# Router, routing values and the first gates of a mixture-of-experts kernel on 8 cores

## The diff under test

The router's three matmuls for each half of the tokens become two: the hi tokens are multiplied once with both parts of the router's weights side by side (32 columns), and the lo tokens with the hi part are added to the first 16 columns. VectorE adds the two halves of the result itself. The logits `lg`, the exponentials `ex` and a reciprocal `inv` move from SBUF to columns 64 to 159 of the router's PSUM bank. The residue of pair 3 goes from VectorE to GpSimd. In a gate, the first matmul waits only for the hi weights, and the third for the residue; the first gate of all waits for the hi tokens, and before its second matmul for the lo tokens. ScalarE's exponential and the bias products wait for a later point of the routing.

```diff
--- before.py
+++ after.py
@@ -22,7 +22,7 @@
 AHEAD = 3
 LONE = 3
 OWN_LAG, CROSS_LAG = 2, 4
-DVE_LO = (1, 3)
+DVE_LO = (1,)
 EXTRA = (10, 12, 14)
 WARM_UP, WARM_MID, WARM_END = 10, 0, 2
 
@@ -89,9 +89,9 @@
         warm = sb("warm", [P, P])
         rt_raw = sb("rt_raw", [P, E])
         rt2 = sb("rt2", [P, 2, E], F32R)
-        lg = sb("lg", [P, CH, E])
+
+        lg, ex, inv = (misc[:, (2 + i) * CH * E:(3 + i) * CH * E].rearrange("p (j e) -> p j e", e=E) for i in range(3))
         lr = sb("lr", [P, CH, E])
-        ex = sb("ex", [P, CH, E])
         ea = sb("ea", [P, CH, E])
         top8 = sb("top8", [P, CH, TOP_K])
         rsum = sb("rsum", [P, 2, CH])
@@ -233,24 +233,25 @@
 
         @block.tensor
         def _(pe):
-            def product(dst, hi, lo, pair):
-
-                nc.tensor.matmul(dst, hi, pair[:, 0, :], start=True, stop=False)
-                nc.tensor.matmul(dst, hi, pair[:, 1, :], start=False, stop=False)
-                return nc.tensor.matmul(dst, lo, pair[:, 0, :], start=False, stop=True)
-
             def split(dst, n, k):
                 w = n % W_RING
                 for b in range(2):
-                    last = product(dst[:, b * T:(b + 1) * T], w_hi[:, w, k, b, :], w_lo[:, w, k, b, :], x2)
+                    out, hi, lo = dst[:, b * T:(b + 1) * T], w_hi[:, w, k, b, :], w_lo[:, w, k, b, :]
+                    nc.tensor.matmul(out, hi, x2[:, 0, :], start=True, stop=False)
+                    if n == 0 and k == 0 and b == 0:
+                        pe.wait_ge(s_xlo, CH)
+                    nc.tensor.matmul(out, hi, x2[:, 1, :], start=False, stop=False)
+                    if k == 0 and b == 0:
+                        wait_lo(pe, n, 1)
+                    last = nc.tensor.matmul(out, lo, x2[:, 0, :], start=False, stop=True)
                 return last
 
             def gate(n):
                 if n >= GATE_RING:
                     pe.wait_ge(s_silu, n - GATE_RING + 1)
                 if n == 0:
-                    pe.wait_ge(s_xlo, CH)
-                wait_lo(pe, n, 1)
+                    pe.wait_ge(s_xhi, CH)
+                pe.wait_ge(s_whi, hi_count(n) - len(pieces(n)) + 1)
                 split(gate_ps[n % GATE_RING], n, 0).then_inc(s_gate, 1)
 
             def up(n):
@@ -302,11 +303,13 @@
             def router():
                 pe.wait_ge(s_rt, 1)
                 for j in range(CH):
-                    last = product(misc[:, j * E:(j + 1) * E], x2[:, 0, half(j)], x2[:, 1, half(j)], rt2)
+                    parts = misc[:, 2 * j * E:2 * (j + 1) * E]
+                    nc.tensor.matmul(parts, x2[:, 0, half(j)], rt2.rearrange("p s e -> p (s e)"), start=True, stop=False)
+                    last = nc.tensor.matmul(parts[:, 0:E], x2[:, 1, half(j)], rt2[:, 0, :], start=False, stop=True)
                 last.then_inc(s_logit, 1)
 
             def bias_products():
-                pe.wait_ge(s_lmax, 1)
+                pe.wait_ge(s_dense, 1)
                 pe.wait_ge(s_cols, 16)
                 nc.tensor.matmul(misc[:, 0:2 * D], nb_col.broadcast_to([P, P]), wqk_raw, start=True, stop=True)
                 nc.tensor.matmul(misc[:, 2 * D:2 * D + 1], wvT, nb_col, start=True, stop=True).then_inc(s_bias, 1)
@@ -431,8 +434,8 @@
             for c in range(1, AHEAD):
                 split_hi(c)
             silu(0)
-            act.wait_ge(s_lmax, 1)
-            nc.scalar.activation(ex[:, :, :], ea[:, :, :], ACT.Silu).then_inc(s_lexp, 1)
+            act.wait_ge(s_lmax, 2)
+            nc.scalar.activation(ex, ea[:, :, :], ACT.Silu).then_inc(s_lexp, 1)
             for n in range(PAIRS):
                 if n > 0:
                     silu(n)
@@ -567,28 +570,31 @@
 
             def routing():
                 dve.wait_ge(s_logit, 1)
-                logits = misc[:, 0:CH * E].rearrange("p (j e) -> p j e", e=E)
-                for j in range(CH):
-                    nc.vector.max(top8[:, j, :], logits[:, j, :])
-                step(nc.vector.tensor_copy(lg[:, :, :], logits))
-
-                nc.vector.scalar_tensor_tensor(out=ea[:, :, :], in0=logits, scalar=-1.0,
+                parts = misc[:, 0:2 * CH * E].rearrange("p (j s e) -> p j s e", s=2, e=E)
+                step(nc.vector.tensor_copy(lr[:, :, :], parts[:, :, 0, :]))
+                step(nc.vector.tensor_tensor(lg, lr[:, :, :], parts[:, :, 1, :], ALU.add))
+                for j in range(CH):
+                    last = nc.vector.max(top8[:, j, :], lg[:, j, :])
+                step(last)
+
+                nc.vector.scalar_tensor_tensor(out=ea[:, :, :], in0=lg, scalar=-1.0,
                                                in1=top8[:, :, 0:1].broadcast_to([P, CH, E]),
                                                op0=ALU.add, op1=ALU.subtract).then_inc(s_lmax, 1)
                 for j in range(CH):
                     last = nc.vector.match_replace(lr[:, j, :], top8[:, j, :], lg[:, j, :], NEG)
                 step(last)
-                step(nc.vector.tensor_tensor(lr[:, :, :], lr[:, :, :], lg[:, :, :], ALU.not_equal))
+
+                nc.vector.tensor_tensor(lr[:, :, :], lr[:, :, :], lg, ALU.not_equal).then_inc(s_lmax, 1)
                 hidden(0)
                 dve.wait_ge(s_lexp, 1)
-                dve.wait_ge(s_lmax, 1)
-                step(nc.vector.tensor_tensor(ea[:, :, :], ea[:, :, :], ex[:, :, :], ALU.subtract))
-                nc.vector.tensor_tensor(lr[:, :, :], ex[:, :, :], lr[:, :, :], ALU.mult)
-                step(nc.vector.reciprocal(ea[:, :, :], ea[:, :, :]))
-                step(nc.vector.tensor_tensor(ex[:, :, :], lr[:, :, :], ea[:, :, :], ALU.mult))
-                step(nc.vector.tensor_reduce(rsum[:, 0, :], ex[:, :, :], AX_X, ALU.add))
+                dve.wait_ge(s_lmax, 2)
+                step(nc.vector.tensor_tensor(ea[:, :, :], ea[:, :, :], ex, ALU.subtract))
+                nc.vector.tensor_tensor(lr[:, :, :], ex, lr[:, :, :], ALU.mult)
+                step(nc.vector.reciprocal(inv, ea[:, :, :]))
+                step(nc.vector.tensor_tensor(ex, lr[:, :, :], inv, ALU.mult))
+                step(nc.vector.tensor_reduce(rsum[:, 0, :], ex, AX_X, ALU.add))
                 step(nc.vector.reciprocal(rsum[:, 1, :], rsum[:, 0, :]))
-                nc.vector.tensor_tensor(dense[:, :, :], ex[:, :, :],
+                nc.vector.tensor_tensor(dense[:, :, :], ex,
                                         rsum[:, 1, :].unsqueeze(2).broadcast_to([P, CH, E]), ALU.mult
                                         ).then_inc(s_dense, 1)
```

## What the kernel has to compute

```python
x = layernorm_without_affine(x)                  # x: (4, 512, 128), eps 1e-5
# attention branch (one head, over channels, per batch row)
h = layernorm(x) * norm_w + norm_b
q, k, v = split(h @ qkv_w.T + qkv_b)
w = softmax(einsum('ncq,nck->nqk', q, k / sqrt(512)), axis=2)
s = einsum('nqk,nck->ncq', w, v) @ proj_w.T + proj_b + x
# mixture of experts: E = 16, F = 352, TOP_K = 8
logits = x @ router_w.T                          # (tokens, 16)
topk_vals, topk_idx = top_k(logits, 8)
dense_w = zeros(tokens, 16).at[topk_idx].add(softmax(topk_vals))
hid = silu(x @ gate_w[e].T) * (x @ up_w[e].T)    # each expert e
ffn = sum_e dense_w[:, e] * (hid @ down_w[e].T)
return x_in + s * silu(ffn)
```

## The kernel as it stood

| | before |
|---|---|
| median of 3 runs | 70.24 us (70.0 to 70.26) |
| the profiled execution's own time | 70.04 us |
| its span, slowest core | 68.3 us (cores 67.5 to 68.3) |
| TensorE matmuls busy | 63.1 us (92%) |
| VectorE / ScalarE / GpSimd busy | 43.0 / 29.8 / 38.8 us |
| chain that ended last | TensorE 76%, DMA 8%, VectorE 8% |
| granted TensorE clock | 0.996 to 1.0 on all cores |

### Profiler output for the unedited kernel

One profiled execution on the slowest core, in us unless ns is written; L12 is line 12 of the kernel. 1 busy time (PEld: TensorE's weight loads), 2 busy tenths in 40 slices (PEclk: granted clock), 3 DMA queues, 4 the chain that ended last, 5 costly groups with the idle time before them and its releaser, 6 DMA issues.

```text
span 68.3 us, 1457 instructions; the slowest of 8 cores (67.5 to 68.3 us)
## 1 busy us (share of the span) xinstructions
PE 63.1 (92%) x508; PEld 61.3 (90%) x508; DVE 43.0 (63%) x122; ACT 29.8 (44%) x61; POOL 38.8 (57%) x45
## 2 busy tenths in 40 slices
PE   3995999899999999999999999999999999999920
PEld 3994999799999999999989988999998999999910
DVE  1146899996644659668996666786999544340330
ACT  0706466692463276326834823475333335030110
POOL 5144361599535087989960998179406789808000
PEclk9999999999999999999999999999999999999999
DMA  0858999999988999999982000000000000000011
GB/s 0 170 113 229 259 332 292 288 349 298 158 101 253 290 333 353 328 337 355 345 315 102 5 0 0 0 0 0 10 0 0 5 0 10 0 0 0 0 38 38
DMA packets 5015, 9.74 MB, mean 143 GB/s; under 512 B 656, under 2 KB 2192, under 8 KB 5008
## 3 DMA queue, kind: packets, MB, share of 16 engines
q1 hardware_dynamic: 4720, 9.57, 47.2%
q10 hardware_dynamic: 288, 0.07, 0.5%
HBM read 9.51 MB, written 0.13 MB: 141 GB/s over the span
## 4 chain that ended last, share of the span: by engine, by line
PE 76%; DMA 8%; DVE 8%; issue 2%; SPq 2%; ACT 1%
PE psum L271 20%; PE psum L238 15%; PE psum L239 13%; PE psum L240 13%; PE psum L286 8%; DMA stage<-w_all 8%; DVE w_lo L185 2%; PE psum L334 2%; DVE lr L581 2%; PE psum L352 1%; PE psum L280 1%; PE psum L361 1%; PE psum L311 1%; SPq L216 1%; SPq L217 1%
## 5 line engine op out<-in xcount | busy, mean ns | idle before, releaser
L185 POOL TENSOR_TENSOR w_lo<-stage,w_hi 128x512 fp32r<-128x512 f32 (+1 forms) x21 | 26.0, 1253 | 14.6 <-ACT w_hi L415 14.5
L238 PE MATMUL psum<-x,w_hi 128*128 128x256 f32 x88 | 26.8, 304 | 0.6 <-POOL w_lo L185 0.4
L240 PE MATMUL psum<-x,w_lo 128*128 128x256 f32 x88 | 24.8, 282 | 0.0
L239 PE MATMUL psum<-x,w_hi 128*128 128x256 f32 x88 | 24.8, 282 | 0.0
L545 DVE TENSOR_TENSOR h<-s_buf,psum 128x512 f32<-128x512 f32 x22 | 15.0, 686 | 11.1 <-PE psum L240 9.9
L421 ACT ACTIVATE s_buf<-psum 128x512 f32<-128x512 f32 x22 | 13.1, 596 | 19.5 <-PE psum L240 19.5
L238 PEld LDWEIGHTS psum<-x,w_hi 128*128 128x128 f32 x88 | 16.7, 190 | 1.3 <-DVE x L615 0.5
L271 PE MATMUL psum<-stage,h 128*128 128x128 f32 x128 | 16.9, 275 | 0.0
L239 PEld LDWEIGHTS psum<-x,w_hi 128*128 128x128 f32 x88 | 16.8, 191 | 0.0
L240 PEld LDWEIGHTS psum<-x,w_lo 128*128 128x128 f32 x88 | 16.7, 190 | 0.0
L415 ACT CAST w_hi<-stage 128x512 fp32r<-128x512 f32 (+1 forms) x24 | 13.5, 581 | 6.9 <-DMA stage<-w_all 6.9
(11 more groups left out here) (106 smaller groups left out, 42.9 us busy)
## 6 DMA issues: line engine op xcount, KB each, us to landing
stage<-w_all SPq DMA_DIRECT2D x20, 384.0 KB, 14.9
stage<-w_all SPq DMA_DIRECT2D x2, 256.0 KB, 5.5
col_sb<-columns SPq DMA_DIRECT2D x1, 322.0 KB, 10.2
stage<-w_all SPq DMA_DIRECT2D x2, 128.0 KB, 4.2
x_sb<-x SPq DMA_DIRECT2D x1, 128.0 KB, 10.3
bqk_bc<-bias_row SPq DMA_DIRECT2D x1, 128.0 KB, 12.8
xT_sb<-xT SPq DMA_DIRECT2D x1, 128.0 KB, 14.5
outT<-yT SPq DMA_DIRECT2D x2, 64.0 KB, 1.6
```

The source lines that it names most:

```text
L185: eng.tensor_tensor(cut(w_lo, c % W_RING, piece), cut(stage, c, piece), cut(w_hi, c % W_RING, piece).bitcast(F32), ALU.subtract).then_inc( ...
L238: nc.tensor.matmul(dst, hi, pair[:, 0, :], start=True, stop=False)
L239: nc.tensor.matmul(dst, hi, pair[:, 1, :], start=False, stop=False)
L240: return nc.tensor.matmul(dst, lo, pair[:, 0, :], start=False, stop=True)
```

## A guess before measuring

TensorE was taken to set the time, by when it enters its unbroken stretch from the third pair on. 0.45 us (pair 3's residue) and 0.24 (order at gate 2) gave 0.7 off 70.24: 69.55 us, range 69.2 to 70.1.

## On the chip

About level: a run takes 0.49% less time than it did.

| | before | after |
|---|---|---|
| median | 70.18 us (20 runs, 69.86 to 71.48) | 69.68 us (20 runs, 69.37 to 70.32) |
| profiled execution, its time / span | 70.04 / 68.3 us | 69.37 / 67.6 us |
| VectorE / GpSimd busy | 43.0 / 38.8 us | 41.6 / 39.6 us |

The ratio after to before is 0.9951, with a 95% interval of 0.9928 to 0.9975: 0.49% or 0.34 us faster, a hair short of the "over 0.5%" that the forecast put first. The medians lie 0.5 us apart, in part because the one before holds four disturbed executions, over 1.5% above the fastest, and the ratios in this document leave such ones out. TensorE's timeline after, on the slowest core (start us, us, engine, line, operation), shows where the time went.

What follows compares the result with a forecast made beforehand.

Steps and rivals of the forecast that it cites:

- over 0.5%: Outcome class for the whole kernel: faster by over 0.5%, chance 0.73; within 0.5% had 0.20 and slower 0.07.
- The sum: At gate 3: start at 12.70 us in place of 13.40, 0.7 us less, 0.45 from pair 3's residue and 0.24 from gate 2.
- the residue of pair 3: Before gate 3: on GpSimd it is ready near 12.8 us, not 13.25 on VectorE; with its gap worth 0.45 us.
- The comparison: In VectorE's routing: the comparison of 32 values a partition should fall from 1.07 us to about 0.2 us.
- the bound of 10.9: On VectorE: the first hidden product ends by 10.9 us, in time for up 2, if the comparison shortens.
- the way to slower: Comparison stays 1.07 us: up 2 waits until 11.9, gate 3 starts at 13.56, time 70.4 us; slower had chance 0.07.
- Gate 3: On TensorE: gate 3 starts at 12.70 us in place of 13.40, and finds pair 3's residue there after two products.
- two later terms of the sum: On TensorE after up 2's start at 11.04 us: 0.77 and 0.89 us, ending the first down products at 12.70.
- The order inside the gates: At gate 2: two products of 0.12 us run before the residue is needed; up 2 starts near 11.04, 0.24 us gained.
- The front: At the start: two router products fewer, 0.11 us each, and an earlier first gate bring about 0.4 us, lost at gate 2.

## Review

### Why the prediction was right, and where it was not

- **The time.** Forecast 69.55 us (69.2 to 70.1), measured 69.68, inside the range; but of the forecast 0.7 us, 0.5 were measured by the medians and 0.34 by the ratio of 0.9951. The sum was read from the slowest core, which had the latest gate 3 of the eight; between the two profiled runs the slowest cores differ by 0.7 us and the times by 0.67, but the median core's second down products start only 0.60 us earlier (14.75 to 14.15).
- **The main cause**, as far as the runs show it, is the place of the routing tiles. In the routing, VectorE instructions with two SBUF inputs stood still whenever GpSimd computed a residue; with one operand in PSUM they don't. With the tiles alone put back in SBUF the kernel took 71.15 us in place of 69.68, slower than the kernel before, and on one core three held-up steps took 0.99 to 1.15 us in place of 0.19 to 0.20. Most of these 1.5 us is the price of having the extra residue on GpSimd at the same time: in the kernel before, that residue moved alone cost 1.0 us. With the tiles in PSUM alone, TensorE's gap ahead of gate 3 was closed to 0.07 us or less on all 16 profiled cores; what that is worth in time stays open, since on those two chips (kernel before at 70.8 and 71.0 us) the time came out unchanged.
- **The step that failed: the residue of pair 3.** The forecast gave 0.45 of its 0.7 us to the move to GpSimd. With pair 3 back on VectorE the kernel took 69.61 us (ratio 0.9927): the move brings nothing measurable, since the freed routing leaves VectorE time to have this residue at 12.39 us, before gate 3 asks for it. The move alone made the kernel 1.5% slower: GpSimd's residues then held up two more routing steps, 1.11 and 1.22 us in place of 0.19. Only together with the tiles in PSUM was it harmless, and where pair 3's transfer lands late it costs again: on the chip where the kernel before took 71.0 us, 0.35 us idle in front of gate 3's third product on one core, and a late second group of down products on four of eight.
- **The comparison.** Forecast: 1.07 us falls to about 0.2. Measured: 0.19. The first hidden product ends at 9.84 + 0.68 = 10.52, ahead of the bound of 10.9. But this was used only as a condition for up 2 (the up product of pair 2), and the same wait was not looked for in the other steps with two SBUF inputs. So the way to slower (70.4 us if the comparison stayed long) was too mild: with the tiles in SBUF the time was 71.15 us.
- **Gate 3.** Forecast 12.70 us, measured 12.69 on the slowest core. That they agree so closely is partly luck: up 2 started at 11.16 us and not at 11.04, and two later terms of the sum, 0.77 and 0.89 us, measured 0.72 and 0.81. GpSimd had pair 3's residue at about 12.92 us, not 12.8, in time for the third product at 13.01. And the gap would have closed without the move of this residue.
- **The order inside the gates.** Forecast 0.24 us, all of it at gate 2. There the third product started at 10.58, just behind the residue's end at 10.53, as forecast; over the eight cores the first down products moved from 12.00 to 11.77 us. With the old waits the kernel took 69.90 us against 69.68, so about 0.2 us is this part's, with intervals that overlap. In the traces it gained 0.15 us up to the first down products on the median core, and about 0.3 more at gate 3, where GpSimd has the residue late: a place that the forecast gave it no share of. So it is the second cause beside the tiles' place.
- **The front.** The router's two products fewer and the early first gate were said to be lost again at gate 2. The residue of pair 2 did end at 10.53 us on the slowest core, 0.1 later than before, and held gate 2's third product; no run took the router alone back, so its share isn't known.
- **Not seen at all:** a later stop. On some cores TensorE waits near 29 and 36 us, mostly on those whose later transfers land late. On a chip where the kernel before took 71.01 us, the whole change had a ratio of 0.9992 (0.9948 to 1.0036), with 0.88 us idle at 35.90 us on one of the slowest cores. There TensorE waited for two VectorE instructions that took 2.52 us beside GpSimd's residues, where two of the same form took 0.60 us alone. That such stops take back the gain is argued from these rows and not shown: the interval also allows the full gain.

### What to carry to other kernels

When a small VectorE instruction takes five times its neighbours' time, set its end beside GpSimd's rows before taking its length for work; if the ends agree on several cores, keep one of its two inputs in PSUM, or don't let the engines overlap. Before work is moved to an idle GpSimd, list every VectorE instruction with two SBUF inputs in the stretch where it will run, and every `tensor_scalar` from SBUF to SBUF: each may wait for the whole of a GpSimd instruction. And a start that is freed by 0.6 us is worth that only as far as the next stop: compare the landing of later transfers with the time at which they will now be asked for.

### What the runs showed of the hardware

- A VectorE instruction on 32 values a partition took 0.19 us alone and 0.52 to 1.33 us when both inputs lay in SBUF and GpSimd was at a 128x512 residue, over the traces of all kernels with the tiles in SBUF. Where the residue stands in a row of its own, they end 0.03 to 0.06 us after it does. This held for the comparison, the products, and scalar_tensor_tensor with a broadcast third operand (1.15 us). The Trainium skill, SBUF — State Buffer, section "Summary: rules for kernel authors", says that whichever of the two issues second is blocked until the first is done; the order of starts and ends in these traces agrees.
- The reduction, which has one input, was not stretched: with pair 3's residue moved alone it took 0.19 us at 12.64 us on core 0, where GpSimd was at two residues from 11.27 to 13.81. But one input is no safeguard by itself: a `tensor_scalar` of 128x128 from SBUF to SBUF took 0.30 us with GpSimd idle and 1.30 us beside a residue.
- The 128x512 residue takes 0.68 us on VectorE and 1.29 us on GpSimd.
- The same program took 70.2 us on one chip and 70.8 and 71.0 us on two others. In the whole change, the copy of pair 9 started at 24.43 us on the median core of the last and at 23.85 us in the run on record.
